# Cross-attention steps with the scores ahead of the last pair's turns, and the maximum ahead of the remainders

### What is the reference?

```
q = (x @ Wq + bq).reshape(B, N, H, hd).transpose(0, 2, 1, 3)
kv = (ctx @ Wkv + bkv).reshape(B, K, 2, H, hd).transpose(2, 0, 3, 1, 4)
k, v = (kv[0], kv[1])
attn = jnp.einsum('bhnd,bhkd->bhnk', q * SCALE, k)
attn = jax.nn.softmax(attn, axis=-1)
out = jnp.einsum('bhnk,bhkd->bhnd', attn, v)
```

### What does the change do?

In each step of a unit, TensorE makes the scores of pair i first and then the turns of pair i - 1. VectorE takes the maximum of the scores first and then writes the remainders of the turned probabilities. ScalarE's order is as it was: rounded parts of the turned probabilities, then the exponential.

```
@@ VectorE @@
                     for i in range(STEPS):
-                        if i >= 1:
-                            probs_lo(i, 0)
-                            probs_lo(i, 1)
                         if i < NP:
                             dve.wait_ge(sem("s_made"), pair0 + i + 1)
                             nc.vector.tensor_reduce(stat[:, 0, c, i:i + 1], S_cols(c, 0, VALID[c]), AX.X, ALU.max,
                                                     negate=True).then_inc(sem("s_max"), 1)
+                        if i >= 1:
+                            probs_lo(i, 0)
+                            probs_lo(i, 1)
@@ TensorE @@
                     for i in range(STEPS):
+                        if i < NP:
+                            scores(i)
                         if i >= 1:
                             turn_probs(i, 0)
                             turn_probs(i, 1)
-                        if i < NP:
-                            scores(i)
```

### What did one profiled run look like?

The page is one execution under the profiler, slowest core; times in us unless marked ns, Lnnn a source line. Parts: engine busy times, 40 slices in busy tenths (PEclk is TensorE's granted clock), DMA queues, the critical chain, the costliest instruction groups (busy, mean ns, idle before and its releaser), DMA issues. The chain is left out here.

```text
span 1579.4 us, 21880 instructions
## 1 busy us (share of the span) xinstructions
PE 1348.1 (85%) x7363; PEld 1163.3 (74%) x7364; DVE 956.2 (61%) x1495; ACT 756.9 (48%) x1322; POOL 45.5 (3%) x50
## 2 busy tenths in 40 slices
PE   5999999999999999999999997306979529999995
PEld 4888888888888888888888886204758428777774
DVE  4666666666666666666666665345747564378782
ACT  3455555555555555455455554211222244387771
POOL 0000000000000000000000000021000030000001
PEclk8999999999999999999999999657979769999998
DMA  4210110110110110010110000275225264579993
GB/s 173 78 54 28 31 53 27 30 53 27 30 53 27 30 53 27 28 55 27 27 56 27 26 12 7 60 167 107 54 52 214 85 233 152 188 276 350 334 320 98
DMA packets 129458, 147.18 MB, mean 93 GB/s; under 512 B 66296, under 2 KB 66680, under 8 KB 129408
## 3 DMA queue, kind: packets, MB, share of 16 engines
q1 hardware_dynamic: 128144, 142.54, 28.9%
q0 software_dynamic: 1280, 4.20, 0.8%
HBM read 126.06 MB, written 20.64 MB: 93 GB/s over the span
## 5 line engine op out<-in xcount | busy, mean ns | idle before, releaser
L497 DVE SCALAR_TENSOR_TENSOR Ks<-ps_scores,bkc,Ks 64x384 fp32r<-64x384 f32 (+2 forms) x254 | 160.5, 632 | 205.2 <-ACT Ks L381 202.3
L459 ACT ACTIVATE Pr<-ps_scores,stat 128x705 f32<-128x705 f32 (+1 forms) x128 | 119.1, 931 | 324.3 <-DVE stat L590 324.3
L147 PE MATMUL ps_scores<-cT_hi,Wkv_hi 128*128 128x384 f32 (+2 forms) x508 | 179.7, 354 | 6.4 <-DVE Wkv_lo L519 6.4
L148 PE MATMUL ps_scores<-cT_lo,Wkv_hi 128*128 128x384 f32 (+2 forms) x508 | 176.0, 346 | 0.0
L149 PE MATMUL ps_scores<-cT_hi,Wkv_lo 128*128 128x384 f32 (+2 forms) x508 | 175.9, 346 | 0.0
L147 PE MATMUL ps_scores<-Wkv_hi,cT_hi 128*128 128x512 f32 (+1 forms) x412 | 168.5, 409 | 7.6 <-DVE Vs L503 7.1
L381 ACT ACTIVATE Ks<-ps_scores,bkc 64x384 fp32r<-64x384 f32 (+2 forms) x254 | 149.4, 588 | 35.5 <-PE ps_scores L149 33.8
L148 PE MATMUL ps_scores<-Wkv_lo,cT_hi 128*128 128x512 f32 (+1 forms) x412 | 162.8, 395 | 0.0
L149 PE MATMUL ps_scores<-Wkv_hi,cT_lo 128*128 128x512 f32 (+1 forms) x412 | 162.7, 395 | 0.0
L503 DVE TENSOR_TENSOR Vs<-ps_scores,Vs 128x512 fp32r<-128x512 f32 (+1 forms) x103 | 71.0, 689 | 133.5 <-ACT Vs L385 133.5
L747 PE MATMUL ps_turn<-ident,Pr 128*128 128x128 f32 x832 | 114.0, 275 | 30.8 <-ACT Pr L459 30.7
(11 more groups left out here) (300 smaller groups left out, 2424.2 us busy)
## 6 DMA issues: line engine op xcount, KB each, us to landing
wu_raw<-in_L_ffn_W_dram SPq DMA_DIRECT2D x64, 1024.0 KB, 7.7
raw<-in_ctx_dram SPq DMA_DIRECT2D x16, 768.0 KB, 4.5
raw<-in_ctx_dram SPq DMA_DIRECT2D x8, 1024.0 KB, 5.2
raw<-in_ctx_dram SPq DMA_DIRECT2D x8, 512.0 KB
o_heads<-U SPq DMA_DIRECT2D x64, 64.0 KB, 1.8
oA<-o_heads SPq DMA_DIRECT2D x8, 512.0 KB, 15.8
sorted_x<-zeros SPq DMA_DIRECT2D x1, 4096.0 KB, 14.7
sorted_out<-zeros SPq DMA_DIRECT2D x1, 4096.0 KB, 24.4
```

The source lines that it names most:

```text
L147: nc.tensor.matmul(out_ap, sh, mh, start=(i == 0), stop=False)
L148: nc.tensor.matmul(out_ap, sh, ml, start=False, stop=False)
L459: nc.scalar.activation(Pr[:, i % 2, 0:VALID[c]], S_cols(c, 0, VALID[c]), ACT.Exp, bias=stat[:, 0, c, i:i + 1], accum_out=stat[:, 1, c, i:i ...
L497: ins = nc.vector.scalar_tensor_tensor(out=Ks[c][64:128, j, o:o + wide], in0=acc[64 * h:64 * h + 64, 0:wide], scalar=bkc[:, j:j + 1], in1= ...
```

### What were the times without the change?

| | before |
|---|---|
| median of 3 runs | 1578.88 us (1578.81 to 1582.57) |
| profiled execution | 1581.12 us, span 1579.4 us |
| busy: TensorE, VectorE, ScalarE | 1348.1, 956.2, 756.9 us |
| 76 to 960 us, 884.0 us: TensorE, VectorE, ScalarE busy | 846.39, 553.33, 472.34 us |
| idle of TensorE before the turns of the probabilities (L747) | 30.8 us, for the exponential 30.7 |
| idle of TensorE before the outputs (L759) | 14.0 us, for remainders (L579) 9.5 |
| idle of TensorE before a projection (L147, values in) | 7.6 us, for VectorE's remainder of values (L503) 7.1 |
| idle of VectorE before the remainder of keys (L497) | 205.2 us, for ScalarE (L381) 202.3 |
| idle of ScalarE before the exponential (L459) | 324.3 us, for the maximum (L590) 324.3 |

### Faster or slower?

The kernel now needs 2.3% less time.

With the change the kernel takes 1544.86 us (median of 4 runs, 1541.38 to 1547.74) against 1580.72 us (4 runs of the kernel before, 1578.81 to 1586.53). The ratio is 0.9773, with a 95% interval of 0.9754 to 0.9791: 36 us or 2.3% faster. The prediction said 1567 us and gave 1558 to 1577.

A forecast was written before the change was run, and what follows sets the result against it. TensorE, nearly always busy in the cross-attention loop, was taken as the bound, so only its pauses could be won: 10 + 3 - 2 + 1 = 12 us, from 1578.9 to 1567 us, range 1558 to 1577.

The forecast's parts named there:

- the last unit: Unit without projections: a step takes about 4.15 us instead of 4.22, some 1 us won over the unit.
- the waits for the exponential: TensorE's pauses ahead of the turns, 22.9 us in 29 places: 10 to 12 us stay, about 10 us won.
- the pause for the bank: TensorE's waits for banks of the projected context, 7.1 us: with the output pauses, 3 us won together.
- the time given back: New TensorE waits ahead of the outputs, since the turns start a score's length later: 2 us lost.
- the strongest way to a slower kernel: One-projection steps: remainders 0.7 us late for outputs, 17 us lost against 12 won, 1584 us; slower given chance 0.05.
- the carried head start: VectorE enters the next step earlier, so the remainders lose little of the time they are pushed back.
- the head start of about 1.1 us: With VectorE's maximum first, maximum, exponential and the projection work behind them come about 1.1 us earlier.

### Why was the prediction wrong in size and right in direction?

The prediction said that the maximum, when VectorE takes it ahead of the remainders, brings the exponential and the projection work behind it forward by 1.1 us, that this takes away pauses of TensorE, and that the kernel would take 1567 us. It took 1544.86 us.

**The main cause.** VectorE's order, the maximum ahead of the remainders, gives the whole gain of the batches (a batch is two units of nine steps, one for each chunk of the context). The maximum, the exponential and the rounding of the projections that ScalarE does behind it come about 1.0 us earlier, and this takes four pauses of TensorE out of every batch, 0.70, 1.31, 1.31 and 1.07 us long. A batch takes 114.67 us instead of 119.25. With VectorE's order changed alone a batch took 114.66 us and the kernel 1552.76 us; with TensorE's order changed alone it took 119.24 us, and the kernel 1592.59 us, more than the 1580.04 us of before. Seven batches won 31.8 us, the first chunk of the eighth 2.0 us, the last unit lost 0.7 us: 33.1 us between the two traces.

**Wrong: what stays of the waits for the exponential.** The prediction took a pause of 0.76 us in the first step of a unit to occur twice a batch and left 10 to 12 of the 22.9 us of waits for the exponential in place; of the rest it expected about 10 us. The pause occurs once a batch, behind the first step of the first chunk only, where TensorE still waits 0.66 us with the change, now ahead of the scores; behind the second chunk's first step it never waited. The other three pauses of a batch went in full. On the row of matmuls, which the prediction used, they are 0.50 + 1.11 + 0.87 = 2.48 us a batch, or 17.4 us over seven batches instead of 10; on the row of weight loads 0.70 + 1.31 + 1.07 = 3.08 us, or 21.6 us. This is the largest part of the miss, and it came from spreading one row of the timeline over all units instead of reading one batch to its end.

**Wrong: the length of a pause.** The prediction took pauses from the row of matmuls, where a pause begins only at the modelled end of the last matmul. There the longest wait for an exponential in a batch is 1.11 us; on the row of weight loads it is 1.31 us, and the step shrank by 1.34 us. Over four pauses, seven times, the 0.2 to 0.3 us are about 6 us. "TensorE: Matmul & The Clock Gate" of the Trainium skill, under "Single matmul latency", describes a matmul's latency as a constant added to its streaming time; the trace agrees in that a matmul of 512 columns lasts 0.39 to 0.40 us in it and the next one starts 0.23 us after its start.

**Wrong: the pause for the bank.** A projection may overwrite its bank only when VectorE has read the values in it for their remainder. The prediction gave this wait and those ahead of the outputs 3 us together. The wait for the bank alone was 1.31 us a batch and went whole, 9.2 us over seven batches. It hung on the same chain: exponential, ScalarE's rounding of the keys, then of the values, then VectorE's remainder.

**Wrong: the time given back.** The prediction allowed 2 us for remainders that come late for the outputs, and named this as the strongest way to a slower kernel, with 1584 us. In the batches nothing was given back: the pauses ahead of the outputs of step 6, a step with one projection, are 0.59 us in both chunks and were 0.66 and 0.68 us before. Over the whole kernel the waits ahead of outputs rose from 14.0 to 18.0 us on the row of matmuls, but that came from the last unit, 12.4 us against 7.5. The reason is that the head start is carried on. When only four steps of 18 had the new order, the outputs did wait, 1.41 us, and the pauses of the three steps with one projection gave 0.3 us each instead of 0.7 to 1.3. With all steps changed, VectorE's keys start 1.0 us earlier too, and it reaches step 6 2.60 us behind the last outputs instead of 3.67 us, so it is ahead by what the remainders lose. With the maximum between the two groups of remainders it came 3.31 us behind them, the outputs waited 1.06 us on the row of matmuls instead of 0.35, and a batch took 116.37 us. The prediction stated the carried head start ("VectorE enters the next step earlier") and did not put it into its sum.

**Wrong: the last unit.** The prediction had about 4.15 us for a step instead of 4.22 and 1 us won over the unit; its own figures give 0.07 us a step, some 0.6 us over eight. The step is 3.85 us at the full clock, but the first steps ran partly at the 1.2 GHz level (granted clock 0.50 from 946 to 951 us, two steps of 5.45 and 5.43 us), so the unit took 36.4 us against 35.7. This hardly counts in the full change, but it sets what the halves are worth. With VectorE's order alone the unit took 45.8 us: the maximum then waits for scores that stand behind the turns, and the granted clock was 0.53 from 950 to 960 us. Which of the two costs how much of the 10 us is not shown. TensorE's order, added to VectorE's, wins these 9 us and nothing else.

**Right.** The work of each engine stayed nearly the same, the gain lay in the pauses of the cross-attention loop, and the head start of about 1.1 us was 1.0 us.

What stays open is why the granted clock fell in some steps of the last unit and not in others. The same unit of the kernel before, with other pauses, has 0.72 from 987 to 991 us, 0.85 from 991 to 995 us and 1.00 from 973 to 987 and from 995 to 1004 us, and there is one profiled execution of each kernel.

### What carries over to other kernels?

Where an engine does two things in a step and another engine waits for one of them, try that one first, even if the other then gets late, and look at what the waiting engine does behind it: that work may give the lost time back in the next step, as in the batches here. In the last unit, which has no such work, the same order alone cost 10 us. "Perfetto Trace Analysis" of the Trainium skill, under "Optimization Strategies", says to work on the engines that block the critical path when the matmul engine idles; here VectorE was busy 61% of the span and blocked by its order, not by its load. To size such a change, take one whole period of the loop from the timeline, list its pauses on the row of weight loads (the four pauses there, 4.39 us, came to the 4.37 us by which their steps shrank), and multiply; a step that does not repeat (the last unit) is to be costed by itself.

### What did the runs show of the hardware?

The granted clock of TensorE differed between stretches that do the same work, in another order or even in the same one. In the last unit of the full change, with outputs, scores and turns in one block and one pause of 1.57 us per step, it was 1.00 from 955 to 968 us; earlier in that unit, with the same order and pauses of 1.62 and 1.37 us, it was 0.50 from 946 to 951 us. With the turns ahead of the scores and one longer wait of 1.97 us per step, as with VectorE's order alone, it was 0.53 from 950 to 960 us, six matmuls of the outputs lasted 1.65 us instead of 0.97 us, and a step of the unit came to about 6 us where about 4.45 us had been expected from the rows at the full clock. With TensorE's order alone the same step with the same two waits (0.55 and 1.04 us in the fifth batch, 0.55 and 1.03 us in the seventh) took 9.85 us at 1.00 and 11.44 us where the clock was 0.58 from 843 to 846 us. The longest pauses just ahead of the stretch at 0.50 were 2.03 and 1.62 us, ahead of the one at 0.53 they were 2.03 and 2.02 us. "TensorE: Matmul & The Clock Gate" of the Trainium skill, under "What's actually happening", has the array at half its clock when it has been idle and at full clock when busy; the stretches at 0.50 to 0.53 and at 1.00 agree with these two levels.
